# New tables of times for the merged ALiBi and second macaron stage

### What is the reference?

```python
x = L0_attn_x                                         # 4 x 512 x 128
x = x + 0.5 * ffn(layernorm(x), weights)              # first macaron stage
x = x + alibi_attention(layernorm(x))                 # 16 heads of 8, 512 x 512 scores
x = x + 0.5 * ffn(layernorm(x), weights)              # second macaron stage, same weights

def ffn(x):                                           # 6 layers
    for i in range(6):
        x = local_attention(shift_tokens(x)) + x      # 16 heads of 64, window of 32 keys back,
                                                      # l2 norm of q and k, rotary tables, Wo
        x = gated_gelu_mlp(layernorm(shift_tokens(x))) + x
    return x
```

### What does the change do?

Only numbers in three tables change: the starts and offsets of `PIPELINE[WT]`, and all of `EARLY` and `ALIBI`. No instruction is added or dropped. Sorted, they give another order on each engine in f2. Folded onto one period, TensorE's order in the steady steps is

On ScalarE `in` comes ahead of `qkv4` and `pt3`, and `qkv3` ahead of `exp6` and `pt1`. On VectorE `stats` comes ahead of `s6`, `newton0` behind `s7` and `xn`, and `squares2` ahead of `rden1` and `rotate3`. On GpSimd `nrm2` and `nrm3` come ahead of `rotate2` and `rotate3`. In the merged start many more parts change places. The diff, cut to a part of its numbers:

```diff
--- before.py
+++ after.py
...
-    WT: ([-5.379125, -12.094408, 18.160314, 121.004894, 139.511490, 158.057317, 176.662650, 195.138091, 213.720700,
-         232.242233, 250.829489, 269.270983, 287.819496, 306.262149, 324.856417, 343.452577, 362.052148, 380.427935], {
...
-        ("newton", 0): {"DVE": 13.669858},
...
-        ("qkv", 2): {"PE": 10.403895, "ACT": 8.424145},
...
-        ("qkv", 3): {"PE": 15.756777, "ACT": 10.006968},
...
-        ("nrm", 2): {"POOL": 26.234231},
...
-        ("s", 7): {"DVE": 32.678046},
...
-        ("nrm", 3): {"POOL": 32.788777},
-        ("pt", 0): {"PE": 30.227661, "ACT": 27.741226},
...
-        ("pt", 1): {"PE": 33.630790, "ACT": 28.344136},
...
-        ("wo", 0): {"PE": 48.295574, "DVE": 46.637224},
...
-        ("xn", 0): {"DVE": 51.366352},
...
-        ("gate", 0): {"PE": 54.885751, "ACT": 50.717604},
...
-        ("exp_table", 0): {"ACT": 51.845288},
...
+    WT: ([9.147711, -25.559659, -1.578471, 125.222807, 144.604135, 163.897299, 183.201813, 202.407714, 221.733919,
+         240.945840, 260.286168, 279.634279, 299.010999, 318.281169, 337.570390, 356.932276, 376.393578, 395.470185], {
...
+        ("newton", 0): {"DVE": 12.612696},
...
+        ("qkv", 2): {"PE": 8.129645, "ACT": 6.114920},
...
+        ("qkv", 3): {"PE": 13.144027, "ACT": 7.392692},
...
+        ("nrm", 2): {"POOL": 29.859374},
...
+        ("s", 7): {"DVE": 30.424135},
...
+        ("nrm", 3): {"POOL": 31.061185},
+        ("pt", 0): {"PE": 31.542407, "ACT": 25.696370},
...
+        ("pt", 1): {"PE": 32.898885, "ACT": 27.896980},
...
+        ("wo", 0): {"PE": 46.615273, "DVE": 46.871400},
...
+        ("xn", 0): {"DVE": 50.075022},
...
+        ("gate", 0): {"PE": 55.296809, "ACT": 52.283864},
...
+        ("exp_table", 0): {"ACT": 53.449590},
...
 EARLY = {
-    ("in", 0): {"PE": [53.040, 85.546, 103.733], "ACT": [50.336, 82.550, 95.018], "DVE": [52.454, 80.829, 99.178]},
-    ("qkv", 0): {"PE": [61.703, 89.291, 104.958], "ACT": [55.352, 82.691, 97.520]},
...
-    ("qkv", 3): {"PE": [75.246, 98.002, 114.702], "ACT": [78.057, 89.455, 109.040]},
...
-    ("out", 0): {"PE": [125.612, 143.169, 162.078], "DVE": [121.939, 139.700, 159.089]},
...
+    ("in", 0): {"PE": [51.404, 77.975, 98.898], "ACT": [43.121, 75.202, 89.945], "DVE": [51.748, 71.473, 89.038]},
+    ("qkv", 0): {"PE": [62.831, 79.153, 101.394], "ACT": [58.091, 75.796, 90.322]},
...
+    ("qkv", 3): {"PE": [71.433, 89.459, 110.983], "ACT": [72.982, 83.991, 109.624]},
...
+    ("out", 0): {"PE": [124.930, 145.422, 166.473], "DVE": [125.408, 144.549, 164.605]},
...
 ALIBI = {
-    "a_project": {"PE": [-25.290, -3.474, 6.694], "ACT": [-10.489, -4.899, 2.078], "DVE": [-4.030, 8.536, 11.340]},
...
-    "a_s": {"PE": [-14.060, -10.798, -8.295, -4.331, -3.021, 0.117, 1.930, 5.251, 8.427, 9.787, 12.734, 15.147,
-        16.562, 16.633, 17.945, 18.433, 18.498, 19.094, 20.150, 20.624, 21.304, 21.950, 22.646, 22.764, 26.285,
-        28.588, 28.691, 32.693, 34.558, 35.267, 37.592, 39.711, 39.821, 42.321, 44.746, 45.930, 48.635, 50.522,
-        52.778, 52.783, 53.318, 55.792, 55.943, 59.446, 64.473, 70.841, 74.592, 75.331]},
...
-    "a_pv": {"PE": [12.772, 18.021, 20.414, 22.234, 30.099, 35.940, 42.264, 50.369, 58.579, 70.698, 76.490,
...
+    "a_project": {"PE": [-39.657, -20.716, -5.904], "ACT": [-22.964, -17.304, -7.995], "DVE": [-24.461, -8.614,
...
+    "a_s": {"PE": [-30.146, -23.782, -12.038, -10.156, -8.007, -6.508, -5.650, -4.125, -2.578, -2.333, -1.364,
+        1.554, 3.726, 3.997, 9.052, 9.227, 11.479, 12.596, 12.842, 12.993, 15.985, 16.138, 17.358, 18.195, 27.032,
+        28.864, 29.129, 29.426, 30.960, 34.271, 38.465, 38.510, 39.237, 42.423, 44.458, 46.887, 49.046, 49.284,
+        49.413, 52.810, 54.818, 59.687, 60.015, 61.642, 61.674, 63.179, 65.042, 65.906]},
...
+    "a_pv": {"PE": [3.251, 8.723, 12.840, 16.391, 29.233, 35.363, 42.429, 49.157, 61.503, 64.705, 70.934, 73.173]},
...
```

More of the change, by code:

```diff
@@ L190 @@
     }),
-    WT: ([-5.379125, -12.094408, 18.160314, 121.004894, 139.511490, 158.057317, 176.662650, 195.138091, 213.720700,
-         232.242233, 250.829489, 269.270983, 287.819496, 306.262149, 324.856417, 343.452577, 362.052148, 380.427935], {
[L193 to L200, removed]
-        ("newton", 0): {"DVE": 13.669858},
-        ("kn", 0): {"POOL": 6.825839},
-        ("qkv", 2): {"PE": 10.403895, "ACT": 8.424145},
-        ("rotate", 2): {"DVE": 14.416144, "POOL": 8.615437},
-        ("squares", 2): {"DVE": 16.758687},
-        ("qkv", 3): {"PE": 15.756777, "ACT": 10.006968},
[L207 to L233, removed]
-        ("nrm", 2): {"POOL": 26.234231},
-        ("s", 6): {"DVE": 29.710055},
-        ("exp", 6): {"ACT": 28.152820},
-        ("s", 7): {"DVE": 32.678046},
-        ("exp", 7): {"ACT": 30.144550},
-        ("nrm", 3): {"POOL": 32.788777},
-        ("pt", 0): {"PE": 30.227661, "ACT": 27.741226},
-        ("pv", 0): {"PE": 35.287724},
-        ("pt", 1): {"PE": 33.630790, "ACT": 28.344136},
[L243 to L247, removed]
-        ("wo", 0): {"PE": 48.295574, "DVE": 46.637224},
-        ("shift", 0): {"PE": 49.945054, "POOL": 45.866399},
-        ("stats", 0): {"DVE": 49.660564, "POOL": 39.053743},
-        ("xn", 0): {"DVE": 51.366352},
-        ("xnT", 0): {"PE": 53.124228, "ACT": 48.537787},
-        ("gate", 0): {"PE": 54.885751, "ACT": 50.717604},
-        ("gelu_table", 0): {"ACT": 49.220792},
-        ("exp_table", 0): {"ACT": 51.845288},
[L256 to L259, removed]
@@ new lines @@
+    WT: ([9.147711, -25.559659, -1.578471, 125.222807, 144.604135, 163.897299, 183.201813, 202.407714, 221.733919,
+         240.945840, 260.286168, 279.634279, 299.010999, 318.281169, 337.570390, 356.932276, 376.393578, 395.470185], {
+        ("in", 0): {"PE": 2.898560, "ACT": -2.745291, "DVE": 1.657496},
+        ("qkv", 0): {"PE": 5.424631, "ACT": -0.173210},
+        ("rotate", 0): {"DVE": 4.086459, "POOL": 1.990355},
+        ("squares", 0): {"DVE": 7.597376},
+        ("qkv", 1): {"PE": 5.755708, "ACT": 1.561091},
+        ("rotate", 1): {"DVE": 5.547175, "POOL": 4.193685},
+        ("squares", 1): {"DVE": 8.910519},
+        ("norm", 0): {"DVE": 9.014847, "ACT": 7.264368},
+        ("newton", 0): {"DVE": 12.612696},
+        ("kn", 0): {"POOL": 7.222697},
+        ("qkv", 2): {"PE": 8.129645, "ACT": 6.114920},
+        ("rotate", 2): {"DVE": 14.430374, "POOL": 11.812052},
+        ("squares", 2): {"DVE": 15.013851},
+        ("qkv", 3): {"PE": 13.144027, "ACT": 7.392692},
+        ("rotate", 3): {"DVE": 17.214905, "POOL": 14.238771},
+        ("squares", 3): {"DVE": 17.396360},
+        ("norm", 1): {"DVE": 18.725966, "ACT": 14.940257},
+        ("newton", 1): {"DVE": 20.453264},
+        ("kn", 1): {"POOL": 16.812296},
+        ("qkv", 4): {"PE": 17.874480, "ACT": 17.636654},
+        ("qkv", 5): {"PE": 19.738023, "DVE": 19.851829},
+        ("rot", 0): {"PE": 16.795606, "ACT": 13.930816},
+        ("rot", 1): {"PE": 20.655317, "ACT": 16.020372},
+        ("rot", 2): {"PE": 23.830836, "ACT": 18.551739},
+        ("rot", 3): {"PE": 25.640856, "ACT": 20.396059},
+        ("s", 0): {"PE": 23.358373, "DVE": 21.227780},
+        ("exp", 0): {"ACT": 19.884376},
+        ("s", 1): {"PE": 27.105605, "DVE": 21.932606},
+        ("exp", 1): {"ACT": 21.044927},
+        ("rden", 0): {"DVE": 26.515845},
+        ("nrm", 0): {"POOL": 22.099802},
+        ("s", 2): {"DVE": 22.379574},
+        ("exp", 2): {"ACT": 21.242784},
+        ("s", 3): {"DVE": 22.613542},
+        ("exp", 3): {"ACT": 22.955013},
+        ("rden", 1): {"DVE": 34.839847},
+        ("nrm", 1): {"POOL": 23.396246},
+        ("s", 4): {"DVE": 26.403080},
+        ("exp", 4): {"ACT": 22.986434},
+        ("s", 5): {"DVE": 26.523878},
+        ("exp", 5): {"ACT": 24.433343},
+        ("nrm", 2): {"POOL": 29.859374},
+        ("s", 6): {"DVE": 29.795844},
+        ("exp", 6): {"ACT": 27.331982},
+        ("s", 7): {"DVE": 30.424135},
+        ("exp", 7): {"ACT": 28.805310},
+        ("nrm", 3): {"POOL": 31.061185},
+        ("pt", 0): {"PE": 31.542407, "ACT": 25.696370},
+        ("pv", 0): {"PE": 34.952946},
+        ("pt", 1): {"PE": 32.898885, "ACT": 27.896980},
+        ("pv", 1): {"PE": 45.901637},
+        ("ot", 0): {"DVE": 37.740742},
+        ("pt", 2): {"PE": 38.103760, "ACT": 34.334589},
+        ("pt", 3): {"PE": 41.265521, "ACT": 37.218983},
+        ("ot", 1): {"DVE": 43.166844},
+        ("wo", 0): {"PE": 46.615273, "DVE": 46.871400},
+        ("shift", 0): {"PE": 51.143542, "POOL": 44.678740},
+        ("stats", 0): {"DVE": 48.879735, "POOL": 43.562978},
+        ("xn", 0): {"DVE": 50.075022},
+        ("xnT", 0): {"PE": 52.539993, "ACT": 47.886952},
+        ("gate", 0): {"PE": 55.296809, "ACT": 52.283864},
+        ("gelu_table", 0): {"ACT": 51.714896},
+        ("exp_table", 0): {"ACT": 53.449590},
+        ("lin", 0): {"PE": 58.097958, "DVE": 57.813812},
+        ("out", 0): {"PE": 60.422996, "DVE": 59.255018},
```

(119 more changed lines are left out.)

### Where does the old version spend its time?

One profiled execution on the slowest core, in us unless ns is written; L12 is line 12 of the kernel. 1 busy time (PEld: TensorE's weight loads), 2 busy tenths in 40 slices (PEclk: granted clock), 3 DMA queues, 4 the chain that ended last, 5 costly groups with the idle time before them and its releaser, 6 DMA issues.

```text
span 906.7 us, 28586 instructions; the slowest of 8 cores (900.7 to 906.7 us)
## 1 busy us (share of the span) xinstructions
PE 828.2 (91%) x9905; PEld 685.4 (76%) x9905; DVE 788.6 (87%) x2952; ACT 797.3 (88%) x2527; POOL 630.3 (70%) x701
## 2 busy tenths in 40 slices
PE   2799999999999999999778998998999999999985
PEld 1588888888888888888655666777877877777774
DVE  6899999999999999997348899898989999989972
ACT  3599999999999999999547878999999999999983
POOL 3888888888888888785245016877888778875550
PEclk9999999999999999999858999999999999999997
DMA  8622332333343333322040005223225332241110
GB/s 214 148 60 55 99 81 78 96 77 85 73 97 89 75 84 99 73 65 55 1 132 26 2 2 163 70 60 106 57 60 136 87 101 62 60 98 54 37 35 6
DMA packets 52969, 69.30 MB, mean 76 GB/s; under 512 B 17117, under 2 KB 37338, under 8 KB 52826
## 3 DMA queue, kind: packets, MB, share of 16 engines
q1 hardware_dynamic: 52826, 67.47, 29.0%
HBM read 35.79 MB, written 0.20 MB: 40 GB/s over the span
## 4 chain that ended last, share of the span: by engine, by line
PE 18%; DVE 14%; ACT 10%; issue 6%; POOL 2%; DVEq 0%; ACTq 0%; POOLq 0%
DVE f_pr L1060 3%; PE f_psQ L1220 3%; ACT L943 2%; DVE f_ss L1042 2%; PE f_psO L1267 2%; PE f_psTA L1230 2%; PE f_psS L1243 2%; DVE f_qk L1029 1%; ACT f_gate L949 1%; ACT f_pr L902 1%; PE f_psTP L1329 1%; PE f_psS L1319 1%; DVE f_swap L1033 1%; PE f_psF L1345 1%; PE f_psTP L1254 1%
## 5 line engine op out<-in xcount | busy, mean ns | idle before, releaser
L902 ACT ACTIVATE f_pr<-f_pr,f_mn 128x96 f32<-128x96 f32 x672 | 244.2, 367 | 2.9 <-DVE f_mn L1060 2.8
L783 POOL TENSOR_TENSOR f_qk<-f_qk,f_swap 128x512 f32<-128x512 f32 x168 | 215.0, 1280 | 37.8 <-DVE f_swap L1033 37.8
L793 POOL TENSOR_TENSOR f_pr<-f_pr,f_rden 128x384 f32<-128x384 f32 x168 | 136.2, 827 | 63.1 <-DVE f_rden L1066 63.1
L1060 DVE CUSTOM_DVE_ANT_0 f_pr<-f_psS,mask,f_norms 128x96 f32<-128x96 f32 x672 | 175.7, 309 | 1.5 <-PE f_psS L1243 0.8
L1220 PE MATMUL f_psQ<-w_high,f_xs_high 128*128 128x512 f32 x252 | 121.2, 481 | 12.2 <-DVE f_xs_high L1005 6.2
L902 ACT ACTIVATION_READ_ACCUMULATOR f_pr<-f_pr,f_mn 128x1 f32 x672 | 129.5, 193 | 0.0
L789 POOL TENSOR_TENSOR f_qk<-f_qk,f_norms 128x512 f32<-128x512 f32 x84 | 87.5, 1042 | 57.6 <-DVE f_norms L1053 57.4
L1254 PE MATMUL f_psTP<-eye,f_pr 128*96 128x128 f32 x672 | 104.5, 279 | 15.0 <-ACT f_prT L909 11.5
L1029 DVE TENSOR_TENSOR f_qk<-f_psQ,f_tabs 128x512 f32<-128x512 f32 x168 | 113.2, 674 | 3.0 <-ACT f_sq L875 2.8
L1033 DVE TENSOR_TENSOR f_swap<-f_psQ,f_tabs 128x512 f32<-128x512 f32 x168 | 114.3, 680 | 0.0
L1042 DVE TENSOR_REDUCE f_ss<-f_sq 128x8 f32<-128x512 f32 x168 | 113.1, 677 | 0.0
(11 more groups left out here) (172 smaller groups left out, 1847.4 us busy)
## 6 DMA issues: line engine op xcount, KB each, us to landing
f_v_half<-f_v SPq DMA_DIRECT2D x42, 384.0 KB, 5.1
f_v_half<-f_v SPq DMA_DIRECT2D x42, 256.0 KB, 3.7
f_wstage<-in_L_ffn_Wqkv SPq DMA_DIRECT2D x24, 384.0 KB, 5.3
f_wo<-in_L_ffn_Wo SPq DMA_DIRECT2D x12, 512.0 KB, 5.6
f_wstage<-in_L_ffn_Wqkv SPq DMA_DIRECT2D x12, 512.0 KB, 6.0
f_w<-in_L_ffn_W SPq DMA_DIRECT2D x12, 341.0 KB
f_v_half<-f_v SPq DMA_DIRECT2D x30, 128.0 KB, 2.5
f_qk<-in_L_ffn_Wqkv SPq DMA_DIRECT2D x6, 256.0 KB, 8.0
```

The source lines that it names most:

```text
L783: nc.gpsimd.tensor_tensor(chunk, chunk, swap[:, k % 2, :], ALU.add).then_inc(rot_ready, 1)
L793: nc.gpsimd.tensor_tensor(group, group, rden[:, 4 * k:4 * k + 4].unsqueeze(2).broadcast_to([P, 4, KEYS]), ALU.mult).then_inc(p_ready, 1)
L902: last = nc.scalar.activation(pr[:, hd, :], pr[:, hd, :], ACT.Exp, scale=-1.0, bias=mn[:, hd:hd + 1], accum_out=row_sum[:, hd:hd + 1])
L1060: last = nc.vector.tensor_tensor_reduce(pr[:, hd, :], S[e][:, k % SU * KEYS:(k % SU + 1) * KEYS], const["mask"][:, int(t == 0), :], norms[ ...
```

### What were the times without the change?

| what | before |
|---|---|
| time, median of 3 runs (us) | 912.72 (908.55 to 914.34) |
| the profiled execution's own time (us) | 908.51 |
| its span on the slowest core, core 1 (us) | 906.7 |
| spans of the 8 cores (us) | 900.7 to 906.7 |
| granted TensorE clock of the 8 cores | 0.967 to 0.977 |
| busy over the span: TensorE, ScalarE, VectorE, GpSimd | 91%, 88%, 87%, 70% |
| DMA, mean busy share of 500 to 540 us | 0.01 and less |

### Faster or slower?

Run time stayed within half a per cent, down by 0.42%.

| what | before | after |
|---|---|---|
| time, median of 20 runs each (us) | 911.75 | 908.0 |
| ratio to before, 95% interval | 1 | 0.9958 (0.994 to 0.9977) |
| the profiled execution's own time (us) | 908.51 | 905.21 |
| its span on the slowest core (us) | 906.7 | 903.4 |

A forecast was written before the change was run, and what follows sets the result against it. TensorE and ScalarE together were taken to hold the stage. Less overlap after ALiBi +6 us, steady steps 0, earlier projections 1 or 2 us back: +5 us on 912.7, about 917 us, range 904 to 932.

The forecast's parts named there:

- 11 us more from ALiBi's last score to the last table load: After ALiBi's last score: new way to the last table load 368 us, scaled by 18.53 / 19.30, 11 more than the old.
- 5 us less for the scores: ALiBi stretch: about 5 of the 11 us are only work that moves behind the last score.
- earlier projections: Start of the stage: projections that come earlier relative to the scores may take 1 or 2 us back.
- The change takes no work away, so it can only win or make waits: TensorE and ScalarE, whole stage: work stays the same, only waits can change; TensorE busy 39.83 of 40 us in ALiBi.
- The old table forecasts what follows ALiBi faithfully: Last ALiBi score to last table load: table 357 us, trace 356.9; steps 18.53 us in the table, 18.55 measured.
- The tiles follow ALiBi with less overlap: +6 us: After ALiBi: 11 us more, about 5 of them only moved work, leaves +6 us from less overlap.
- I count the steady steps as unchanged, 0 us: Steady steps: TensorE's order nearly the old one, ScalarE keeps 9.3 us of waiting for the first rotary transposes; 0 us.
- The strongest way to the other side: Steady steps: hidden transposes' wait shortens 15 steps by 0.7 us each, start unchanged, about 902 us; faster by over 1%: 0.20.

### Why was the prediction wrong?

Forecast was 917 us, slower than before by 0.5%, with 904 to 932 as the range. Measured were 908.0 us against 911.75, a ratio of 0.9958 (0.994 to 0.9977). The time lies in the range, the direction was wrong. The sum had 11 us more from ALiBi's last score to the last table load, 5 us less for the scores, as work that only moves behind them, and 1 or 2 us off for earlier projections. Measured were 1.8 us more and 4.9 us less, so the two stretches together became 3.1 us shorter where they were forecast 6 us longer.

**The main cause of the measured gain** is TensorE's order of ALiBi's 48 score matmuls. Each uses 32 of 128 rows, and scores that stand side by side run at the same time: one takes 0.43 us (427 ns, median of 184), two take 0.43 us (431 ns, median of 67). The old order had them in 35 runs, the new one has 25. From the first score to the last weighted sum, TensorE's busy time, less what a lower clock added to it, fell from 63.0 to 59.9 us, and the stretch itself from 68.4 to 65.3 us. With ten runs parted again and all else left new, the stretch took 70.0 us and the kernel 1.0013 (0.9991 to 1.0034) of the time before: the gain was gone. Neighbours alone don't pay: seven more in the old order cut TensorE's work by 2.3 us, but waits and lower clock grew, and the time was 0.9996 (0.9971 to 1.0021). Which part of the new order keeps such waits away is not shown.

**"The change takes no work away, so it can only win or make waits" was the step that failed.** No instruction went, but TensorE's time for them did. With TensorE busy for 39.83 of 40 us I took it as a fixed amount of work, and so looked for waits only, where there were none to win. The row of the score matmuls itself (32x512 out of 128 rows) and the list of `a_s` in the table could have told it.

**"The old table forecasts what follows ALiBi faithfully" was wrong.** I read 18.55 us per step from 207 exponentials in 240 us. A stretch of 240 us holds whole bursts of 16, so that count is off by up to one step in 13; the distances between table loads say 19.04 us, 0.5 us more than the table's 18.53. That the table's 357 us met the trace's 356.9 us was chance. The new table says 19.30 us per step, and the steps are 18.91 us: the order improved where the table's times rose by 4%. Times that serve only as keys for sorting forecast nothing.

**"The tiles follow ALiBi with less overlap: +6 us" did not come.** From the last score to the first table load it is 40.5 us against 38.6 (7.3 + 33.2 against 5.5 + 33.1), 1.9 us more, and these are parts that moved behind the last score. The earlier projections, which I gave 1 to 2 us, are not what paid: they kept their places when the parted scores took the gain away.

**"I count the steady steps as unchanged, 0 us" has the right sum with the wrong reasons.** The 17 steps took 317.9 us before and 317.8 us after. But a step in which the clock doesn't fall is 0.13 us shorter (with the first steps 2.7 us in all, 317.6 to 314.9 us, on the core without falls), and ScalarE's wait that I held for fixed at 9.3 us fell to 3.1 us in 240 us. This is given back by TensorE's clock, which falls to 0.50 for 3.4 us in some steps: 17 steps on eight cores took 1.4 us more, 2.1 per core or 3 us. The falls come with the new steady order: with the old steady order behind the new start no steady step had one.

**The strongest way to the other side** was that hiding the transposes' wait would win 0.7 us in each step. Done alone in the old order it moved the wait: in 240 us 5.0 us less for ScalarE's copy, 4.8 us more for `hs` (the half that VectorE normalises), the step still 19.04 us. And undone in the new order it cost 2.5% (1.015 to 1.0344): ScalarE's new order rests on it, and TensorE's clock fell in most steps as well.

Not settled is why the clock falls in some layer-end steps and not in others with the same waits, and which of the remaining moves on ScalarE, VectorE and GpSimd gives the 0.13 us. (GpSimd's moves are, put exactly: `nrm2` stood ahead of `rotate2` already; `nrm3` passes `rotate2` and `rotate3`, `rotate1` passes `stats`, `kn1` goes behind `tables`, and `shift` moves ahead of `kn0`.) Nor is a kernel tried with the new pairs and no falls.

### What carries over to other kernels?

- Busy time is no fixed amount of work. Before pricing another order, look for matmuls that fill only part of the array's rows, and count how many of them stand side by side in each order; here ten runs fewer were worth 3 us of 908.
- A change of places on one engine may be worth nothing alone, as the other engines' orders have to fit it. One exchange of two parts on TensorE, made alone in the old order, gained nothing; undone alone in the new order, it cost 2.5%.
- Read a step's length from the distances of an instruction that comes once in it, on every core, and look at the granted clock beside it. A count in a window is off by a burst, and a median hides that some steps gained and others lost.

### What did the runs show of the hardware?

- Two matmuls of 32 rows, with operands in different rows, take 431 ns from the start to the next part, one takes 427 ns, at the full clock (medians of 67 and 184 on the eight cores before).
- In the changed kernel's layer-end steps TensorE idled for 1.3 us in two waits, one right behind the other (0.94 us for `hs`, 0.36 us for a copy). In 12 of 32 such places behind the first its granted clock then was 0.50 for 3.4 us, which made the step 1.4 us longer. The same pair of waits on core 0 had no fall, and in the old order with `qkv3` ahead of `pt1`, where a single wait of 1.02 to 1.25 us stands in every step, one of 96 steps had one.
- The clock is worth much of the spread between cores. Over 19 executions of the changed kernel with eight cores each, 0.01 of mean granted clock went with 4.7 us of span (correlation -0.75). Averaged over executions (15 of the kernel before, 19 of the changed one), the cores took 904.3 us at a clock of 0.972 before and 900.8 us at 0.970 after: less time at a clock that was no higher.
